# Softmax blocks one item sooner on VectorE, value copy behind the scatters, slot list four items sooner

**Profiler page.** The page is one execution under the profiler, slowest core; times in us unless marked ns, Lnnn a source line. Parts: engine busy times, 40 slices in busy tenths (PEclk is TensorE's granted clock), DMA queues, the critical chain, the costliest instruction groups (busy, mean ns, idle before and its releaser), DMA issues.

```text
span 3599.0 us, 64286 instructions
## 1 busy us (share of the span) xinstructions
PE 2469.6 (69%) x21226; PEld 1202.1 (33%) x21226; DVE 2795.2 (78%) x4286; ACT 2502.1 (70%) x1717; POOL 2328.4 (65%) x1603
## 2 busy tenths in 40 slices
PE   4663557767676666777888886667676666667666
PEld 2341112222222222226776663222222222222224
DVE  6888998888888888873433347999989898988991
ACT  1110988888888888883333336888888888888883
POOL 1222888887887878763434447877777787777760
PEclk9896888888888889878999998878888887878885
DMA  6774122222322222227878882322322222323222
GB/s 245 292 279 142 39 71 84 80 87 80 105 77 78 77 82 85 87 71 235 243 240 245 243 244 78 87 86 82 104 82 80 81 75 83 89 70 90 82 79 77
DMA packets 366244, 435.33 MB, mean 121 GB/s; under 512 B 48674, under 2 KB 282994, under 8 KB 366067
## 3 DMA queue, kind: packets, MB, share of 16 engines
q1 hardware_dynamic: 284658, 278.53, 24.7%
q0 software_dynamic: 57216, 143.22, 12.1%
q10 hardware_dynamic: 24192, 11.02, 1.1%
HBM read 233.83 MB, written 198.77 MB: 120 GB/s over the span
## 4 chain that ended last, share of the span: by engine, by line
DVE 26%; ACT 22%; issue 14%; PE 13%; SPq 10%; DMA 2%; ACTq 0%; DVEq 0%; POOLq 0%; POOL 0%
DVE u_dve L1098 12%; PE ps L1190 9%; DVE u_dve L1093 8%; ACT u_dve L1023 7%; SPq L1297 4%; ACT u_dve L1021 4%; ACT u_pool L1021 4%; SPq L1298 3%; ACT at_sb L1037 2%; SPq L1309 2%; ACT u_dve L1017 2%; DVE mx L1120 2%; PE ps L1253 2%; DVE ps L1068 1%; DVE ml L1125 1%
## 5 line engine op out<-in xcount | busy, mean ns | idle before, releaser
L1098 DVE SCALAR_TENSOR_TENSOR u_dve<-s_win,rpos,ps_here 128x512 f32<-128x512 f32 x1792 | 1198.2, 741 | 219.7 <-PE ps L1190 170.6
L1190 PE MATMUL ps<-u_dve,wsel 128*32 128x512 f32 x6144 | 956.9, 752 | 399.4 <-ACT u_dve L1021 201.3
L954 POOL TENSOR_TENSOR u_pool<-s_win 128x4096 f32<-128x4096 f32 x128 | 1021.4, 7980 | 83.9 <-PE ps L1190 77.6
L1023 ACT ACTIVATE u_dve<-u_dve 128x4096 f32<-128x4096 f32 x224 | 810.0, 3616 | 48.2 <-DVE u_dve L1098 48.1
L1093 DVE TENSOR_TENSOR u_dve<-s_win,ps_here 128x4096 f32<-128x4096 f32 x160 | 703.9, 4416 | 36.3 <-PE ps L1190 36.0
L942 POOL DMA_INDIRECT yg<-yslot_dram,slot_now x512 | 486.2, 950 | 201.7 <-issue 145.5
L933 POOL DMA_INDIRECT xslot_dram<-xr,slot_now x512 | 495.4, 967 | 179.2 <-issue 144.2
L1021 ACT ACTIVATE u_dve<-u_dve,bdmg_sb 128x4096 f32<-128x4096 f32 x128 | 474.7, 3709 | 6.5 <-DVE u_dve L1093 4.6
L1021 ACT ACTIVATE u_pool<-u_pool,bdmg_sb 128x4096 f32<-128x4096 f32 x128 | 474.2, 3704 | 0.0
L1190 PEld LDWEIGHTS ps<-u_dve,wsel 128*32 128x32 f32 x6144 | 191.2, 126 | 814.5 <-issue 532.1
L1388 DVE TENSOR_TENSOR u_pool<-u_pool,ps 128x512 f32<-128x512 f32 x168 | 115.6, 688 | 337.7 <-ACT u_pool L1373 337.7
(11 more groups left out here) (144 smaller groups left out, 3170.1 us busy)
## 6 DMA issues: line engine op xcount, KB each, us to landing
band<-band_dram SPq DMA_DIRECT2D x32, 2048.0 KB, 8.4
xslot_dram<-zero SPq DMA_DIRECT2D x16, 2688.0 KB, 9.1
u_dve<-xslot_dram SPq DMA_DIRECT2D x168, 256.0 KB, 3.6
yslot_dram<-u_dve POOLq DMA_DIRECT2D x168, 256.0 KB, 3.2
band_dram<-ml SPq DMA_DIRECT2D x64, 512.0 KB, 5.2
u_dve<-in_w_expert SPq DMA_DIRECT2D x336, 64.0 KB, 2.8
s_win<-s_dram SPq DMA_DIRECT2D x64, 288.0 KB, 6.4
s_dram<-s_sb POOLq DMA_DIRECT2D x16, 1024.0 KB, 4.6
```

Of the source, the lines that this page charges most:

```text
L954: pool.tensor_tensor(item_buffer(n), windows(par, ty, d0, 8), s_win[:, par, ty, PAD:PAD + TC].unsqueeze(1).to_broadcast([P, 8, TC]), ALU.s ...
L1023: act.activation(u, u, ACT.Gelu).then_inc(gelu_done, 1)
L1098: last = dve.scalar_tensor_tensor(out=item_buffer(n)[:, d, :], in0=s_win[:, par, ty, d0 + d + 1:d0 + d + 1 + TC], scalar=rpos[:, d0 + d:d0 ...
L1190: last = pe.matmul(logit[32 * g:32 * g + 32, :], wsel[:, ty, q, :], item_buffer(n)[:, d, :], start=(q == 0), stop=(q == 3))
```

**Timings so far.**

| | before |
|---|---|
| time, median of 3 runs | 3607.47 us (3599.3 to 3616.2) |
| profiled execution: time, span | 3600.81 us, 3599.0 us |
| DVE (VectorE) busy | 2795.2 us, 78% |
| ACT (ScalarE) busy | 2502.1 us, 70% |
| PE (TensorE) busy | 2469.6 us, 69% |
| POOL (GpSimd) busy | 2328.4 us, 65% |
| DVE subtraction by position, L1098, 128x512 | 1792 x 741 ns, idle before 219.7 us |
| DVE subtraction, L1093, 128x4096 | 160 x 4416 ns, idle before 36.3 us |
| POOL subtraction, L954, 128x4096 | 128 x 7980 ns |
| ACT Gelu, L1023 / L1021, 128x4096 | 3616 / 3709 ns |
| PE granted clock, mean | 0.854 |

**Computes.**

```python
xn = layernorm(x)                                   # x: (8, 1024, 128)
disp = (xn @ W_disp) -> (B, 16 heads, T, 16);  val = (xn @ W_val) -> (B, 16, T, 8)
strain = windows(disp, 64) - disp[:, :, :, None, :]
bond_logits = gelu(strain @ W_strain + rel_emb @ W_pos) @ W_bond
damage = sigmoid(gelu(strain @ W_dmg + b_dmg) @ W_dmg_out + b_dmg_out)
weights = softmax(where(cmask, bond_logits - 10.0 * damage, -inf))   # over 64 places
attn = einsum('bntd,bntde->bnte', weights, windows(val, 64)) @ W_cproj
routed, shared = top-8 of 160 experts (gate, silu, down), one shared expert
out = x + attn + routed + shared
```

**Change tried.** On VectorE the four softmax blocks move from items 8 to 11 to items 7 to 10, and within an item from behind the subtraction to in front of it (and in front of the routed sums at item 7). On GpSimd the copy of the values (`spread`) moves behind the indirect transfers of item 7. On ScalarE the next step's slot list (`bring`) is copied at item 9 instead of 13. Nothing else is changed.

```diff
--- before.py
+++ after.py
@@ -955,8 +955,6 @@
                                 item_buffer(n), windows(par, ty, d0, 8),
                                 s_win[:, par, ty, PAD:PAD + TC].unsqueeze(1).to_broadcast([P, 8, TC]),
                                 ALU.subtract).then_inc(sub_pool, 1)
-                        if "a" in st and n == 7 and par == 0:
-                            spread(it - 1)
                         if "y" in st and n == 12:
 
                             if some(it - 1):
@@ -966,6 +964,8 @@
                             pool.tensor_tensor(y_sb[:], y_sb[:], part_t[:], ALU.add).then_inc(y_ready, 1)
                         if "i" in st and n % 4 == 3:
                             route(s, par, n // 4)
+                        if "a" in st and n == 7 and par == 0:
+                            spread(it - 1)
 
                 steps(pool, step)
 
@@ -1022,7 +1022,7 @@
                             else:
                                 act.activation(u, u, ACT.Gelu).then_inc(gelu_done, 1)
 
-                        if n == 13 and "i" in st and (not isinstance(s, int) or s + 1 < end):
+                        if n == 9 and "i" in st and (not isinstance(s, int) or s + 1 < end):
                             bring(s + 1, it + par, 1 - par)
                         if "s" in st and n == 12:
                             act.wait_ge(tokens_in, 4 * s)
@@ -1077,44 +1077,9 @@
                 def step(s, it, par, st):
                     for n in range(NI):
                         cgrp, d0, ty = offsets(n)
-                        if half == 1 and "s" in st and n == 7 and some(s - first):
-                            add_routed(s - first, 1 - par, 1)
-                        if half == 1 and "i" in st and n == 15:
-                            add_routed(s - first + 1, par, 0)
-                        if "i" in st and n % 4 not in on_pool:
-                            if dve_of[n] == 1:
-                                dve.wait_ge(win_loaded[par], 32 * it + 32)
-                                dve.wait_ge(here_done, s + 1)
-
-                            if some(NI * s + buffer_free(n)):
-                                dve.wait_ge(item_done, NI * s + buffer_free(n))
-                            here = ps_here[:, ty, :]
-                            if ty or n in biased:
-                                last = dve.tensor_tensor(item_buffer(n), windows(par, ty, d0, 8),
-                                                         here.unsqueeze(1).to_broadcast([P, 8, TC]), ALU.subtract)
-                            else:
-
-                                for d in range(8):
-                                    last = dve.scalar_tensor_tensor(
-                                        out=item_buffer(n)[:, d, :], in0=s_win[:, par, ty, d0 + d + 1:d0 + d + 1 + TC],
-                                        scalar=rpos[:, d0 + d:d0 + d + 1], in1=here, op0=ALU.add, op1=ALU.subtract)
-                            last.then_inc(sub_dve, 1)
-
-
-                        if n % 4 == 0 and ("i" in st if n > 4 else "e" in st):
-                            k = 4 * s + cgrp - 2
-                            dve.wait_ge(tanh_done, k + 1)
-                            if n > 4:
-
-                                if some(4 * (s - 1)):
-                                    dve.wait_ge(turned, 4 * (s - 1))
-                            dve.scalar_tensor_tensor(out=lg[:, par if n > 4 else 1 - par, (cgrp - 2) % 4, :],
-                                                     in0=tanh_sb[:, (cgrp - 2) % 2], scalar=-5.0,
-                                                     in1=ps_l[:, (cgrp - 2) % 2], op0=ALU.mult,
-                                                     op1=ALU.add).then_inc(logits_in, 1)
-                        if "s" in st and 8 <= n <= 11:
-
-                            j = n - 8
+                        if "s" in st and 7 <= n <= 10:
+
+                            j = n - 7
                             dve.wait_ge(turned, 4 * (s - 1) + j + 1)
                             logit = ps_u[:].rearrange("p (d h) -> p d h", h=HH)
                             dve.tensor_reduce(mx[:, j, :], logit.rearrange("p d h -> p h d"), AX.X, ALU.max)\
@@ -1124,6 +1089,41 @@
                             dve.wait_ge(max_in, 4 * (s - 1) + j + 1)
                             dve.tensor_tensor(ml[:, j], logit, mx[:, j, :].unsqueeze(1).to_broadcast([P, D, HH]),
                                               ALU.subtract).then_inc(tokens_in, 1)
+                        if half == 1 and "s" in st and n == 7 and some(s - first):
+                            add_routed(s - first, 1 - par, 1)
+                        if half == 1 and "i" in st and n == 15:
+                            add_routed(s - first + 1, par, 0)
+                        if "i" in st and n % 4 not in on_pool:
+                            if dve_of[n] == 1:
+                                dve.wait_ge(win_loaded[par], 32 * it + 32)
+                                dve.wait_ge(here_done, s + 1)
+
+                            if some(NI * s + buffer_free(n)):
+                                dve.wait_ge(item_done, NI * s + buffer_free(n))
+                            here = ps_here[:, ty, :]
+                            if ty or n in biased:
+                                last = dve.tensor_tensor(item_buffer(n), windows(par, ty, d0, 8),
+                                                         here.unsqueeze(1).to_broadcast([P, 8, TC]), ALU.subtract)
+                            else:
+
+                                for d in range(8):
+                                    last = dve.scalar_tensor_tensor(
+                                        out=item_buffer(n)[:, d, :], in0=s_win[:, par, ty, d0 + d + 1:d0 + d + 1 + TC],
+                                        scalar=rpos[:, d0 + d:d0 + d + 1], in1=here, op0=ALU.add, op1=ALU.subtract)
+                            last.then_inc(sub_dve, 1)
+
+
+                        if n % 4 == 0 and ("i" in st if n > 4 else "e" in st):
+                            k = 4 * s + cgrp - 2
+                            dve.wait_ge(tanh_done, k + 1)
+                            if n > 4:
+
+                                if some(4 * (s - 1)):
+                                    dve.wait_ge(turned, 4 * (s - 1))
+                            dve.scalar_tensor_tensor(out=lg[:, par if n > 4 else 1 - par, (cgrp - 2) % 4, :],
+                                                     in0=tanh_sb[:, (cgrp - 2) % 2], scalar=-5.0,
+                                                     in1=ps_l[:, (cgrp - 2) % 2], op0=ALU.mult,
+                                                     op1=ALU.add).then_inc(logits_in, 1)
                         if "t" in st and n == 6:
                             dve.wait_ge(av_done, 8 * (s - 2))
                             dve.reciprocal(oinv[:], ps_o[:, :, :, HS]).then_inc(o_scale, 1)
```

More of the change, by code:

```diff
@@ L1079, in step @@
                         cgrp, d0, ty = offsets(n)
+                        if "s" in st and 7 <= n <= 10:
+                            j = n - 7
+                            dve.wait_ge(turned, 4 * (s - 1) + j + 1)
+                            logit = ps_u[:].rearrange("p (d h) -> p d h", h=HH)
+                            dve.tensor_reduce(mx[:, j, :], logit.rearrange("p d h -> p h d"), AX.X, ALU.max)\
+                                .then_inc(max_in, 1)
+                            if j == 0 and some(32 * (s - 1)):
+                                dve.wait_ge(band_out, 32 * (s - 1))
+                            dve.wait_ge(max_in, 4 * (s - 1) + j + 1)
+                            dve.tensor_tensor(ml[:, j], logit, mx[:, j, :].unsqueeze(1).to_broadcast([P, D, HH]),
+                                              ALU.subtract).then_inc(tokens_in, 1)
                         if half == 1 and "s" in st and n == 7 and some(s - first):
```

**After the run.** Change in run time: -1.4%.

The change took 3559.61 us against 3606.26 us before: ratio 0.9864 (95% interval 0.9831 to 0.9897), 47 us faster. The ratio is an estimate over the executions of both kernels and not the quotient of the two medians, which is 0.9871. The forecast was 3545 us with a range of 3505 to 3590. The profiled execution has a span of 3558.8 us (before 3599.0).

The account below looks back on a forecast made before the run. VectorE's order between items 4 and 12 was taken to hold the other engines back. Gains of 15 steps x 2.0 plus 15 x 2.8, 72 us, less some 10 us, gave 3545 us, range 3505 to 3590.

Parts of the forecast that it names:

- The long idle times shrink far more than the step: Second half: TensorE's 174.8 us and the tanh's 82.1 us of idle time shrink far more, since VectorE itself becomes the limit.
- The size of a step: Items 4 to 12, replayed to the exponential: some 2.8 us sooner in the second half, 2 us in the first.
- the price: On VectorE, item 8's subtraction stands behind blocks 0 and 1, about 3 us later; VectorE may wait for block 1.
- the sum: Whole kernel: 15 steps x 2.0 plus 15 x 2.8 is 72 us, less some 10 us for projection delays and returning waits.
- The way to a slower kernel: VectorE, waiting for turned blocks, starts items 8 to 10 late, 1 us in 30 steps: 3635 us; chance of slower 0.07.
- The side moves should not count: GpSimd is about twenty us ahead of its consumers, so the earlier slot list and later value copy should give nothing.

**Why the forecast was right in direction and somewhat too large.**

**The main cause.** VectorE's order of the softmax blocks made the kernel faster. With that part alone it took 3568.66 us against 3608.52 us before (ratio 0.9893), 39.9 of the 46.8 us that the whole change gave beside the same runs (3561.69 us, ratio 0.9864). With the value copy and the slot list moved and VectorE's order left alone it took 3604.23 us against 3607.36 us. TensorE can't go past item 5 until VectorE has been through block 0 (the first of the four softmax blocks), and block 0 stood behind a whole subtraction of 5.4 us, in the second half behind 4.7 us of routed sums too. The Trainium skill, page "Perfetto Trace Analysis", section "Tensor Engine Instruction (MATMUL, LD_WEIGHTS)", calls VectorE, ScalarE and GpSimd strict FIFO engines; the trace agrees, since the 1.4 us of block 0, ready to be done, stood until the subtraction ahead of it had ended, with TensorE idle 11.24 us for it in the second-half step from which the forecast was worked out.

**Two parts of one mechanism.** The forecast spoke of block 0 and of ScalarE's tanh, which waits for TensorE's item 7. With block 0 early but blocks 1 to 3 behind the subtractions of items 8 to 10, the kernel took 3581.07 us: only about half of the gain. The other half comes with the place of blocks 1 to 3 in front. With these blocks behind, two waits of ScalarE were left in the second half. One is its copy of the first part of the band of the step before last, which stands in front of Gelu 10 and which TensorE may turn only when block 3 is through: 72.0 us, where it had been 61.0 us before and was gone after the change. The other is the tanh: 37.2 us, where it had been 82.1 us before and was gone after. How the 20 us divide between the two isn't shown. The forecast doesn't name the first.

**The long idle times shrink far more than the step: right.** In the second half TensorE's wait for softmax blocks went from 174.8 to 58.9 us and the tanh's from 82.1 us to none. The time fell by 47 us over the whole kernel. ScalarE's idle time in front of its Gelus of line 1023 rose from 48.2 to 199.6 us over the whole kernel, released by VectorE's subtractions: the limit moved to VectorE, as forecast.

**The size of a step: right where it was read, 2.0 and 2.8 us.** The forecast replayed one step of each half and had the exponential at its end 2.0 us sooner in the first half and 2.8 us in the second. Taken from the start of the turning of block 0, it came 2.0 us sooner (40.9 instead of 42.9 us) and 3.3 us sooner (43.5 instead of 46.8 us) in these two steps; the price, item 8's subtraction some 3 us later, measured 2.6 us in the second. Between exponentials, the steps without an output projection became shorter by 2.4 us in the first half (80.4 to 78.0, the mean of 8) and 2.8 us in the second (84.8 to 82.0, the mean of 7); a second profile gave 2.1 and 3.3.

**Where the sum failed: 30 steps.** The forecast multiplied these two sizes by 15 steps each, 72 us, took off 10 us for steps in which the output projection delays block 0 and for waits that return, and so expected 62 us. Both stretches replayed were even steps (counted from 0) that open the repeated body of the loop. There VectorE is late: TensorE began item 0 late, 3.89 us idle with nothing in the profile to wait for, and VectorE waited 6.43 us for that item. So VectorE ended item 6 about 4 us after TensorE began to turn block 0, and block 0 was ready for it. The lines of that kernel before:

```profile
2857.60 3.64 PE L1190 MATMUL ps<-u_dve,wsel 128*32 128x512 f32 x16 [3.89 <-issue]
...
2861.31 5.36 DVE L1098 SCALAR_TENSOR_TENSOR u_dve<-s_win,rpos,ps_here 128x512 f32<-128x512 f32 x8 [6.43 <-PE ps L1190]
```

In 14 odd steps TensorE also projects the attention output of an earlier chunk before it turns block 0, and there VectorE is 1 to 3 us early instead. Before, the stall there was smaller (TensorE's wait for block 0 was 2.6 to 2.8 us in the first half and 4.6 to 5.9 us in the second, against 7.6 and 11.2 us in the steps that open the loop's body). After, VectorE waits 1.3 to 4.2 us for block 0, in the first half some 2 us more for block 1, and all its subtractions move back. These steps came out at 1132.0 us after 1131.6 us before, where the sum had 6 x 2.0 + 8 x 2.8 = 34 us for them. The forecast took off 10 us for them and for the ends of the steps; 34 were due. Without them the sum is 9 x 2.0 + 7 x 2.8, some 38 us, against 40.2 us between the spans and 47 us between the medians.

**The way to a slower kernel was real, in the steps with a projection.** The forecast feared that VectorE, waiting for turned blocks in front of a subtraction, would start items 8 to 10 late in every step. With the new order in the 14 projection steps alone these made the kernel 7.3 us slower than without it (3611.49 against 3604.23 us). It is the mechanism that was named: VectorE stood still 3.31 us for block 0 and 2.06 us for block 1 in one such step. It didn't hold in every step.

**"The side moves should not count": nearly.** Moving the value copy and the slot list gave 3.1 us alone and by the medians 7.0 us on top of the new order, the latter hardly clear of the scatter. The wait that they remove is real (GpSimd's transfers waited 53.2 us for the slot list in the second half before, and no more after). But the transfers then wait 44.6 us for VectorE's sums, and GpSimd runs ahead of its consumers: ScalarE's Gelus on GpSimd's items show 0.0 us of idle time before them in both kernels.

**Open.** With the old order put back in the projection steps the kernel should have gained about 1 us in each, and took 3571.78 us, some 10 us more than the change. The order of such a step thus seems to act on its neighbours. The only profile of that kernel was its fastest execution, at its highest granted clock, and doesn't show where. Nor is it shown where the 7 us of the side moves lie, or whether TensorE's granted clock had a share in the gain (see the last section).

**What to carry to other kernels.**

A small operation that releases another engine belongs in front of a long one on its engine, as soon as its input is ready; the price is that the engine stands still where the input isn't ready, so look at who comes first, in every kind of step. Before multiplying the gain of one replayed step by the number of steps, compare a few marks (here: end of item 6 against the first turning) in each kind of step, the loop's first and those with extra stages. An idle time that vanishes is worth only as much as the next limit leaves, and waits of two engines in one chain are the same stall told twice: here 198 us of waits in one half against 47 us of time.

**What the runs showed of the hardware.**

TensorE's item 0 began 3.3 to 3.9 us late with nothing in the profile to wait for ("issue"; 3.89 us in the step shown) eight times in the kernel before. The loop runs five times in each half; the late start stands in the step that opens its body, in all passes but the first. In these steps VectorE lagged most.

The mean granted clock of TensorE was 0.854 before and 0.859 after in the profiled executions, but one execution of each tells little. Over the 23 executions of the kernel before that ran beside four of the experiments it was 0.850 (0.843 to 0.855), over the 8 of the change 0.859 (0.856 to 0.871). Within one kernel the executions with a higher clock were mostly the shorter ones: 3590.78 us at 0.855 and 3617.32 us at 0.846 before, 3544.16 us at 0.871 after. A line through the executions of each kernel gives about 1.2 us less for each 0.001 of clock. By this estimate up to 11 of the 47 us could go with the clock, and with the clocks made equal the kernel with the old order in the projection steps would still lie some 9 us above the change. No run holds the clock fixed, so a share of it in the gain is neither shown nor refuted. Against a large share speak two numbers. The item matmuls on VectorE's buffers took 768 ns in the mean after and 752 before, so the work that pays for a low clock was not done faster. And with the new order in the projection steps alone the clock rose as well (0.855 in the mean of 12 executions, against 0.850 with the two side moves alone), while that kernel was 7.3 us slower.
